# First group's context, keys and queries among the experts' blocks, the second group's fetches between the scalings

## The chip, the cores and the metric

The kernel runs on 1 core of one Trainium2 chip. The metric is the device time of one execution in microseconds (us). Matrix work is done by TensorE (PE), element-wise work by VectorE (DVE), ScalarE (ACT) and GpSimd (POOL); SP issues most of the transfers.

## What is computed

Two layers on `x` and `ctx`, both (32, 128, 128) f32. Cut to what matters:

```python
x = x + L0_xattn(layernorm(x), ctx)            # gated attention, 8 heads of 16
t = layernorm(x)                                # 4096 tokens of 128
top_vals, top_idx = top_k(t @ gate_w, 2)        # each token goes to 2 of 8 experts
x = x + sum_k softmax(top_vals)[k] * relu(t @ w1[top_idx[k]]) @ w2[top_idx[k]]
q, k, v = layernorm(x) @ w_q, ctx @ w_k, ctx @ w_v      # 16 heads of 64
x = x + softmax(q k^T / 8) v @ w_o
x = x + L1_ffn(layernorm(x))                    # a small MLP per unit, 64 units of 16
```

## The kernel before, in words

The 32 batch entries are 8 groups (`NG`) of 4 entries (`G`), 512 tokens each. One program with an order of its own for every engine, written out by hand, and semaphores between them. Three stages follow each other.

**Tokens.** For each group: gated attention, layer norm, choice of two experts, and on POOL eight indirect transfers (`send`, L574) that put the rows of the group into `routed`, a DRAM tensor with one region per expert. The sends of the last two groups (16 of them) still run when the next stage is under way.

**Experts.** 23 blocks (`NB`) of 512 rows. The first 8 (`E0`) are the first 512 rows of each expert, the rest come from a table that DVE computes meanwhile (`block_table`). Block i has four steps (`u = 4i + c`). On PE: `up(u)` (three matmuls for a product of f32 precision, L1626 to L1628), `down(u - 3)` in the same form, at c = 1 `tokens(i + 1)` (four transposes, L1632, into bank TB0), at c = 0 `turn_out(i - 2)` (four transposes into bank TB1). ACT makes the high part of each operand, DVE (or POOL for the weights from block 8 on) the low part. SP's order per block is `load_block(i)` (two weight loads of 256 KB, L452 and L453, and the rows `xs`, L456, each with waits), then for i = 1 to 4 `fill_tails(i - 1)` (L419: wait for `tails_ready`; two zero fills of 256 KB), at i = 8 the loads of two groups' context (`load_ctx`, L465), and `store_block(i - 4)` (L460). `load_block(8)` waits for all sends before it issues anything. Outputs go to `yout` in DRAM.

**Attention.** Steps K, two for each entry M = K // 2. Group g needs: `context(g)` (transposes, PE), its high part (ACT L984) and low part (DVE L1483); projections `proj J`, each three matmuls and one copy by ACT (L969), J % 8 < 4 keys, otherwise queries; eight `fetch` transfers of expert rows on POOL (L633), `combine` (L640, L644, L648) which makes `x2`, `moments2` (DVE L1124, L1128), `rsqrt` (POOL), `normalise2` (ACT L736), `query(g)` (transposes), high part (ACT L993), low part (DVE L1488). Per entry: `scores(M)` (L1866), row maxima (DVE L1459), exponentials (ACT L977), reciprocals (DVE L1464), `scale_probs` on POOL (L663, twice), transposes and their copies (L1469), `values`, `weighted` (L1943), `outputs1` (L1957). The banks TB0 and TB1 form a ring that projections, values, contexts, queries and outputs take in turn (`job`). Before the first scores the loop runs K = -16 to -1: `context(0)` at K = -15, keys J = 0 to 3 at K = -8 to -5, `query(0)` at K = -5, queries J = 4 to 7 at K = -4 to -1. `fetch(1, 0)` on POOL stands at K = -4 and waits until all blocks are stored; fetches stand before the scaling at even K and behind it at odd K.

## Time and profile before

| | us |
|---|---|
| median of 3 runs (925.82 to 934.65) | 925.92 |
| the profiled execution | 925.26 |
| its span, first to last instruction | 923.4 |
| PE busy | 836.5 (91%) |
| PE weight loads busy | 606.8 (66%) |
| DVE busy | 605.3 (66%) |
| ACT busy | 581.7 (63%) |
| POOL busy | 457.3 (50%) |

The page has 40 slices of the span, 23 us each. PE's share is nine tenths or more in most of them; it is low in the slices from 231 to 277 us (change from the tokens to the experts) and drops once more where the attention begins. The clock granted to TensorE is 1.2 GHz (0.50) in the tokens' stage and 2.4 GHz (1.00) later, with dips at the changes of stage. "Idle before" in a timeline is the time an engine stood still in front of an instruction, and the name behind the arrow is what ended that.

### The profile page before, as it was taken

Reading aid. Unit: us, or ns where it says so; the run is one execution under the profiler, and the core shown is the slowest. Engines: PE = TensorE matmul, PEld = TensorE weight load, DVE = VectorE, ACT = ScalarE, POOL = GpSimd, SP = SyncE. Lnnn points to the kernel's source line nnn. Section 1 sums busy time; section 2 is a strip of 40 time slices with the busy share of each in tenths; the row PEclk is TensorE's granted clock in tenths of the full one; section 3 lists DMA queues with packets and bytes.
Section 4 is the critical chain, followed back from the end, with each engine's and each line's share of the span. In section 5 each row is a group of like instructions: output and inputs, shape, how many; then the busy total and the mean of one; then the engine's idle time right before and its main releaser. Section 6 shows DMA issues by size and latency. Waiting matters only on the chain.

```text
span 923.4 us, 18833 instructions
## 1 busy us (share of the span) xinstructions
PE 836.5 (91%) x6221; PEld 606.8 (66%) x6221; DVE 605.3 (66%) x1531; ACT 581.7 (63%) x1868; POOL 457.3 (50%) x503
## 2 busy tenths in 40 slices
PE   2699989999369699997899999999999999999996
PEld 1345544544247588885687777777777777777774
DVE  3566877676747575663476767667676676666774
ACT  3566655554337466664666677776867768677664
POOL 3234567655432235572555646366474564743341
PEclk9987775555569899998999999999999999999999
DMA  6201110000246536651100000010100101000000
GB/s 176 102 13 47 38 44 29 21 21 21 89 136 200 149 126 180 175 160 63 30 5 18 5 12 14 4 41 5 32 16 5 38 7 29 19 2 13 1 13 23
DMA packets 51520, 49.03 MB, mean 53 GB/s; under 512 B 8272, under 2 KB 37984, under 8 KB 51424
## 3 DMA queue, kind: packets, MB, share of 16 engines
q1 hardware_dynamic: 47328, 39.44, 14.2%
q0 software_dynamic: 4096, 8.40, 3.1%
q8 instruction: 50, 0.82, 0.4%
q14 instruction: 46, 0.38, 0.1%
HBM read 31.04 MB, written 16.78 MB: 52 GB/s over the span
## 4 chain that ended last, share of the span: by engine, by line
PE 57%; DVE 4%; issue 2%; ACT 1%; DMA 1%; SPq 0%; POOL 0%; DVEq 0%
PE bank L1632 10%; PE pair L1866 7%; PE bank L1943 7%; PE bank L1626 7%; PE bank L1957 6%; PE bank L1628 6%; PE bank L1627 6%; DVE fzone L1474 2%; PE bank L1917 2%; PE pair L1626 2%; PE pair L1628 2%; PE pair L1627 2%; PE bank L1925 1%; DMA fzone<-routed 1%; PE bank L1932 1%
## 5 line engine op out<-in xcount | busy, mean ns | idle before, releaser
L977 ACT ACTIVATE fzone<-pair,fzone 128x128 f32<-128x128 f32 x512 | 182.1, 383 | 79.8 <-DVE fzone L1459 79.8
L663 POOL TENSOR_TENSOR fzone<-fzone 128x512 f32<-128x512 f32 x128 | 132.9, 1040 | 148.8 <-DVE fzone L1464 148.2
L1632 PE MATMUL bank<-ident,fzone 128*128 128x128 f32 x884 | 146.8, 292 | 38.9 <-ACT fzone L736 17.6
L1632 PEld LDWEIGHTS bank<-ident,fzone 128*128 128x128 f32 x884 | 108.5, 149 | 78.6 <-ACT fzone L736 20.6
L977 ACT ACTIVATION_READ_ACCUMULATOR fzone<-pair,fzone 128x1 f32 x512 | 114.3, 223 | 0.0
L574 POOL DMA_INDIRECT routed<-fzone,idx x64 | 65.5, 1023 | 94.1 <-issue 82.9
L1469 DVE COPY fzone<-bank 128x512 f32<-128x512 f32 x128 | 88.4, 691 | 27.6 <-PE bank L1632 26.6
L1422 DVE SCALAR_TENSOR_TENSOR rzone<-bank,rzone 128x512 fp32r<-128x512 f32 x92 | 63.4, 691 | 59.7 <-ACT rzone L918 59.1
L1459 DVE TENSOR_REDUCE fzone<-pair 128x4 f32<-128x512 f32 x128 | 82.3, 685 | 19.8 <-PE pair L1866 19.7
L633 POOL DMA_INDIRECT fzone<-yout,gidx x64 | 62.7, 980 | 63.0 <-issue 46.9
L918 ACT ACTIVATE rzone<-bank 128x512 fp32r<-128x512 f32 x92 | 55.0, 597 | 49.6 <-PE bank L1628 49.4
L1162 DVE TENSOR_TENSOR fzone<-pair,fzone 128x512 f32<-128x512 f32 x64 | 44.2, 690 | 60.4 <-ACT fzone L795 41.9
L969 ACT ACTIVATE fzone<-bank 128x512 f32<-128x512 f32 x128 | 77.2, 603 | 9.0 <-PE bank L1628 5.4
L1696 PE MATMUL pair<-fzone 32*128 32x256 f32 x256 | 74.2, 588 | 3.8 <-DVE fzone L1162 3.5
L1866 PE MATMUL pair<-fzone 64*128 64x128 f32 x1024 | 74.4, 285 | 0.7 <-issue 0.7
L1943 PEld LDWEIGHTS bank<-fzone 128*64 128x64 f32 x1024 | 54.6, 137 | 28.1 <-DVE fzone L1474 15.4
L1943 PE MATMUL bank<-fzone 128*64 128x128 f32 x1024 | 70.0, 279 | 1.9 <-issue 0.6
L1016 ACT ACTIVATE fzone<-bank,f_cols 128x512 f32<-128x512 f32 x56 | 43.6, 778 | 43.5 <-PE bank L1917 43.5
L1866 PEld LDWEIGHTS pair<-fzone 64*128 64x128 f32 x1024 | 62.2, 187 | 12.0 <-issue 10.6
L1957 PE MATMUL bank<-wo,fzone 128*128 128x128 f32 x512 | 67.9, 276 | 0.4 <-DVE fzone L1479 0.4
L1479 DVE COPY fzone<-bank 128x512 f32<-128x512 f32 x64 | 43.9, 685 | 31.5 <-PE bank L1943 31.3
L1957 PEld LDWEIGHTS bank<-wo,fzone 128*128 128x128 f32 x512 | 62.2, 192 | 0.8 <-DVE fzone L1479 0.8
(301 smaller groups left out, 1844.0 us busy)
## 6 DMA issues: line engine op xcount, KB each, us to landing
fzone<-in_L_ffn_w_dram SPq DMA_DIRECT2D x46, 256.0 KB, 3.0
fzone<-routed SPq DMA_DIRECT2D x23, 256.0 KB, 4.0
yout<-fzone SPq DMA_DIRECT2D x23, 256.0 KB, 4.2
routed<-fzone SPq DMA_DIRECT2D x17, 256.0 KB, 3.3
fzone<-in_ctx_dram SPq DMA_DIRECT2D x16, 256.0 KB, 3.2
fzone<-in_x_dram SPq DMA_DIRECT2D x8, 256.0 KB, 3.0
out_dram<-fzone SPq DMA_DIRECT2D x7, 256.0 KB, 2.4
routed<-fzone,idx POOLq DMA_INDIRECT x64, 2.3
```

Source lines behind the costliest of these rows:

```text
L663: gp.tensor_tensor(pr[Q % 4], pr[Q % 4], pm[Q % 4][:, 2, :].unsqueeze(2).to_broadcast([P, HQ, P]), ALU.mult).then_inc(p_ready.sem, 1)
L969: sc.activation(dst[:, J % 4, :], ring("proj", J), ACT.Copy).then_inc(ring_free[bank_of("proj", J)], 1)
L977: last = sc.activation(pr[Q % 4][:, c, :], ABANK[i][:, P * c:P * c + P], ACT.Exp, bias=m[:, 0, c:c + 1], accum_out=m[:, 1, c:c + 1])
L1459: v.reduce_max(pm[(2 * M + i) % 4][:, 0, :], heads4(ABANK[i]), AX, negate=True).then_inc(a_max.sem, 1)
L1469: v.tensor_copy(flat(pts[i]), PTB[:, :]).then_inc(pts_ready.sem, 1)
L1626: pe.matmul(o, lh, rh, start=start, stop=False)
L1627: pe.matmul(o, lh, rl, start=False, stop=False)
L1632: last = pe.transpose(dst[:, P * b:P * b + P], src[:, b, :], ident[:])
L1696: last = pe.matmul(pair[:, i, 0:2 * P], cT[g % 2][part, b, :], qm[g % 2][part, b].rearrange("p h i -> p (h i)"), start=True, stop=True)
L1866: last = pe.matmul(ABANK[i][:, P * c:P * c + P], qt[U % 2][part, c, cols], kt[U % 2][part, c, cols], start=True, stop=True)
L1943: last = pe.matmul(dst[D1 * i:D1 * i + D1, P * c:P * c + P], vv[M % 3][:, 2 * c + i, :], pts[i][:, c, :], start=True, stop=True)
L1957: last = pe.matmul(HACC[:, P * b:P * b + P], ot[M % 2][:, c, :], wo[:, HQ * half + c, :], start=(M % NM == 0 and c == 0), stop=(half == 1 ...
```

## The change

**On SP** `fill_tails(i)` moves one block later (behind `load_block(i + 2)`). At block 8 the two context loads come first, behind a wait for the tails alone, then the wait for the table, the weights' loads, and only before the rows `xs` the wait for all sends.

**On PE** `context(0)` is made at block 7, c = 0, in bank HB; at block 7, c = 1, between `up(29)` and `tokens(8)`, the eight key projections of the first group (J 0 to 3 and 8 to 11) in the banks TB0 and HB in turn, each of which ACT copies (`keys_first`), and `tokens(8)` waits for all eight copies. `query(0)` is made at block 22, c = 3, in HB; ACT normalises for it at blocks 21 and 22. The last `turn_out(22)` moves into the attention loop at K = -3 and into HB, so the ring's first jobs are queries J = 4 and 5.

**Second group.** Its fetches stand at K = -1 to 6, each behind `scale_probs(K)`, `combine` at K = 7 and 8 (before: 4 and 5), `moments2(1)` at K = 9 (7), `rsqrt` at K = 10 (8), `normalise2(1)` at K = 11 (9), `query(1)` at K = 13 (11). Query projection J = 20 stands right behind `query(1)` in K = 13 (before: K = 12), J = 21 and 22 at K = 14, J = 23 at K = 15. The later groups are as before.

The diff, cut to its core:

```diff
+        KEYS_0 = [0, 1, 2, 3, 8, 9, 10, 11]
+        KBANK = [TB0, HB]
+        turn_of = {J: i for i, J in enumerate(KEYS_0 + [J for J in range(NJ) if J not in KEYS_0])}
+        SECOND = 13
+        def query_step(g):
+            return SECOND if g == 1 else 11
+        def projections(K):
+            if SECOND - 1 <= K <= SECOND + 2:
+                return {SECOND + 1: [K + 7, K + 8], SECOND + 2: [K + 8]}.get(K, [])
+            J = K + 2 * AHEAD
+            return [J] if 0 <= J < NJ and J not in KEYS_0 else []
...
                 if i == E0:
+                    sp.wait_ge(tails_filled, 16 * E0)
+                    load_ctx(0)
+                    load_ctx(1)
                     sp.wait_ge(table_ready, 1)
-                    sp.wait_ge(tails_filled, 16 * E0)
-                    for g in range(NG - 3, NG):
-                        sp.wait_ge(sent[g % 3].sem, sent[g % 3].at(g // 3))
...
                 if i < E0:
                     first_rows_sent(i)
+                elif i == E0:
+                    for g in range(NG - 3, NG):
+                        sp.wait_ge(sent[g % 3].sem, sent[g % 3].at(g // 3))
                 sp.dma_start(xs[i % 2], rows.rearrange("o (p c) d -> p (o c) d", p=P)).then_inc(r_in[i % 2].sem, 16)
...
-                if 1 <= i <= E0 // 2:
-                    fill_tails(i - 1)
-                if i == E0:
-                    load_ctx(0)
-                    load_ctx(1)
+                if 2 <= i < E0 // 2 + 2:
+                    fill_tails(i - 2)
...
+                if f == 0:
+                    n = K + 1 if -1 <= K <= 8 else 12 if K == 10 else -1
-                if K % 2 == 0 and 1 <= f + 1 < NG:
+                if K % 2 == 0 and 1 < f + 1 < NG:
                     prepare(f + 1, n)
                 if 0 <= K < NJ:
                     scale_probs(K)
-                if K % 2 == 1 and 1 <= f + 1 < NG:
+                if (K % 2 == 1 or f == 0) and 1 <= f + 1 < NG:
                     prepare(f + 1, n)
...
+            def keys_first(J):
+                act.wait_ge(u_done.sem, u_done.at(turn_of[J]))
+                sc.activation(kt[J // 8][:, J % 4, :], KBANK[turn_of[J] % 2], ACT.Copy).then_inc(keys_0, 1)
...
                 if c == 0 and i + 1 < NB:
                     weight_high(i + 1)
+                if i == E0 - 1 and c == 0:
+                    context_high(0)
+                if i == E0 - 1 and c == 1:
+                    for J in KEYS_0:
+                        keys_first(J)
...
+            def key_first(J):
+                i, cols = turn_of[J], slice(P * (4 * (J // 8) + J % 4), P * (4 * (J // 8) + J % 4) + P)
+                if i == 0:
+                    pe.wait_ge(split_low, 3)
+                    pe.wait_ge(low_0, 1)
+                    pe.wait_ge(xsl_ready.sem, xsl_ready.at(E0 - 1))
+                pe.wait_ge(keys_0, max(i - 1, 0))
+                split(KBANK[i % 2], w_hi[1][:, cols], w_lo[1][:, cols], flat(cTh[0]), flat(cTl[0]),
+                      True, True).then_inc(u_done.sem, 1)
...
             tokens(0)
-            for u in range(FC * NB + FC + 1):
+            for u in range(FC * NB + 3):
                 i, c = u // FC, u % FC
                 if u < FC * NB:
                     up(u)
+                if i == E0 - 1 and c == 0:
+                    context_first()
+                if i == E0 - 1 and c == 1:
+                    for J in KEYS_0:
+                        key_first(J)
+                    pe.wait_ge(keys_0, len(KEYS_0))
                 if c == 1 and i + 1 < NB:
                     tokens(i + 1)
                 if 3 <= u < FC * NB + 3:
                     down(u - 3)
+                if i == NB - 1 and c == 3:
+                    query_first()
                 if c == 0 and i >= 2:
                     turn_out(i - 2)
...
+                    if K == -3:
+                        turn_out(NB - 1)
...
+                        elif k == query_step(g + 1):
                             query(g + 1)
+                    if K == SECOND:
+                        project(K + 7)
```

## Rows read from the trace of the kernel before

**Rows 1.** Stretches: us; busy us of PE, PEld, DVE, ACT, POOL; clock; DMA share; GB/s.

```profile
375.00:400.00 25.00, 25.00 (x126) 20.68 (x126) 15.27 (x24) 16.69 (x33) 13.73 (x13) 1.00 0.59 172
...
425.00:450.00 25.00, 18.25 (x93) 12.60 (x92) 5.96 (x11) 12.29 (x34) 7.40 (x8) 0.86 0.17 52
```

**Rows 2.** The waits of the DMA queue of SP between 225 and 330 us.

```profile
SPq L419 <- DVE fzone L1275: 16.8, 1, 16.8
```

**Rows 3.** Timelines of SP, then of DVE: start, us, engine, line, out<-in, [idle before <-releaser].

```profile
267.57 0.34 SPq L452 DMA_DIRECT2D fzone<-in_L_ffn_w_dram  x1
...
255.81 0.69 DVE L1393 TENSOR_TENSOR rzone<-fzone,rzone 128x512 fp32r<-128x512 f32 x1
```

**Rows 4.** Timeline of PE in the experts' stage.

```profile
272.67 1.12 PE L1632 MATMUL bank<-ident,fzone 128*128 128x128 f32 x4 [6.07 <-DMA fzone<-routed]
...
300.82 0.60 PE L1632 MATMUL bank<-ident,fzone 128*128 128x128 f32 x4
...
307.45 0.60 PE L1632 MATMUL bank<-ident,fzone 128*128 128x128 f32 x4
...
321.55 1.12 PE L1632 MATMUL bank<-ident,fzone 128*128 128x128 f32 x4 [7.28 <-DMA fzone<-routed]
...
330.66 0.60 PE L1632 MATMUL bank<-ident,fzone 128*128 128x128 f32 x4
```

**Rows 5.** Timeline of POOL over the sends; transfers by SP's queue (packets, MB), 258 to 312 us.

```profile
259.11 0.96 POOL L574 DMA_INDIRECT routed<-fzone,idx  x1 [1.78 <-issue]
...
296.98 0.96 POOL L574 DMA_INDIRECT routed<-fzone,idx  x1 [3.50 <-issue]
...
310.92 1.32 POOL L574 DMA_INDIRECT routed<-fzone,idx  x1 [1.79 <-PE bank L1628]
...
q1 hardware_dynamic: 6624, 7.87, 47.9%
```

**Rows 6.** Chain of waits before block 8's tokens; then landings of the tokens' loads.

```profile
310.92 2.61 DMA routed<-fzone,idx
...
316.09 5.41 DMA fzone<-routed
...
DMA to landing us min/median/max: 2.8/3.1/5.4
```

**Rows 7.** The trace by short stretches, columns as in Rows 1.

```profile
316.00:318.00 2.00, 0.00 (x0) 0.00 (x0) 0.00 (x0) 0.00 (x0) 0.00 (x0) 0.76 0.96 256
...
430.00:432.00 2.00, 1.12 (x3) 0.96 (x4) 0.69 (x1) 0.01 (x1) 0.47 (x1) 0.50 0.57 159
...
308.20:310.90 2.70, 2.70 (x14) 2.21 (x13) 2.08 (x4) 1.69 (x5) 0.93 (x1) 1.00 0.08 24
```

**Rows 8.** Timeline of PE from the experts' end into the attention.

```profile
427.22 0.66 PE L1632 MATMUL bank<-ident,fzone 128*128 128x128 f32 x4 [0.69 <-ACT fzone L923]
...
438.71 0.47 PE L1626 MATMUL bank<-rzone,wq_h 128*128 128x512 f32 x1 [1.50 <-DVE rzone L1488]
...
440.33 0.50 PE L1626 MATMUL bank<-rzone,wq_h 128*128 128x512 f32 x1
...
442.73 1.16 PE L1866 MATMUL pair<-fzone 64*128 64x128 f32 x16 [0.73 <-issue]
...
448.09 1.16 PE L1866 MATMUL pair<-fzone 64*128 64x128 f32 x16
...
454.80 1.16 PE L1866 MATMUL pair<-fzone 64*128 64x128 f32 x16
...
461.31 1.16 PE L1866 MATMUL pair<-fzone 64*128 64x128 f32 x16
```

**Rows 9.** Timeline of POOL in the attention's first steps.

```profile
446.46 1.03 POOL L663 TENSOR_TENSOR fzone<-fzone 128x512 f32<-128x512 f32 x1 [1.75 <-DVE fzone L1464]
...
458.38 1.90 POOL L640 TENSOR_TENSOR fzone<-fzone,wts 128x1024 f32<-128x1024 f32 x1 [1.62 <-DMA fzone<-yout,gidx]
...
463.59 1.27 POOL L648 TENSOR_TENSOR fzone<-fzone,x 128x512 f32<-128x512 f32 x1
```

More of the change, by code:

```diff
@@ L309, in build @@
                 job["val", M] = len(job)
-            if 0 <= K + 2 * AHEAD < NJ:
-                job["proj", K + 2 * AHEAD] = len(job)
-            if k == 1 and 0 <= g + 1 < NG:
+            for J in projections(K):
+                job["proj", J] = len(job)
+            if k == 1 and 0 < g + 1 < NG:
                 job["ctx", g + 1] = len(job)
@@ L671, in prepare @@
             def prepare(g, n):
-                if n < 8:
+                if 0 <= n < 8:
                     fetch(g, n)
@@ L929, in expert_rows, with context_high, query_high, queries_first @@
                 sc.activation(flat(yo[i % 2]), TB1[:, :], ACT.Copy).then_inc(yo_ready.sem, 1)
+            def context_high(g):
+                act.wait_ge(ca_turned.sem, ca_turned.at(g))
+                act.wait_ge(v_done.sem, v_done.at(NM * (g - 1) - 1))
+                sc.activation(flat(cTh[g % 2]), turned("ctx", g), ACT.Copy).then_inc(cth_ready.sem, 1)
+            def query_high(g):
+                act.wait_ge(xg_turned.sem, xg_turned.at(g))
+                act.wait_ge(u_done.sem, u_done.at(NK * g - 1))
+                sc.activation(flat(x3h), turned("query", g), ACT.Copy).then_inc(x3h_ready.sem, 1)
+            def keys_first(J):
+                act.wait_ge(u_done.sem, u_done.at(turn_of[J]))
+                sc.activation(kt[J // 8][:, J % 4, :], KBANK[turn_of[J] % 2], ACT.Copy).then_inc(keys_0, 1)
+            def queries_first(b):
+                act.wait_ge(ln_rstd[2].sem, ln_rstd[2].at(0))
+                last = sc.activation(xg[:, b, :], x2[0][:, b, :], ACT.Identity, bias=nbias[2][:, b:b + 1],
+                                     scale=rstd[2][:, b:b + 1])
+                if b == G - 1:
+                    last.then_inc(xg_ready.sem, 1)
             head_outputs(NG - 1, G - 1)
@@ L988, in normalise2 @@
                 normalise(2, g, x2[g % 2], xg, xg_ready)
-            def query_high(g):
-                act.wait_ge(xg_turned.sem, xg_turned.at(g))
-                act.wait_ge(u_done.sem, u_done.at(NK * g - 1))
-                sc.activation(flat(x3h), ring("query", g)[:, :], ACT.Copy).then_inc(x3h_ready.sem, 1)
             def normalise3(g):
@@ L1048, in _ @@
                         exponentials(M, 0)
-                    if 0 <= K + 2 * AHEAD < NJ:
-                        projected(K + 2 * AHEAD)
+                    for J in projections(K):
+                        projected(J)
                     if 0 <= M < NS:
@@ L1053, in _ @@
                 else:
-                    if 0 <= K + 2 * AHEAD < NJ:
-                        projected(K + 2 * AHEAD)
+                    for J in projections(K):
+                        projected(J)
                     if 0 <= u < NG:
@@ L1834, in _ @@
                     down(u - 3)
+                if i == NB - 1 and c == 3:
+                    query_first()
                 if c == 0 and i >= 2:
@@ L2016, in _ @@
                         inner(u, c)
-                    if 0 <= K + 2 * AHEAD < NJ:
-                        project(K + 2 * AHEAD)
+                    for J in projections(K):
+                        project(J)
                     if 0 <= M - 1 < NS:
@@ L2027, in _ @@
                         values(M)
-                    if 0 <= K + 2 * AHEAD < NJ:
-                        project(K + 2 * AHEAD)
+                    for J in projections(K):
+                        project(J)
+                    if K == -3:
+                        turn_out(NB - 1)
                     if 0 <= u < NG:
```

84 lines of the change are left out of this document (52 added, 32 removed).

## The prediction

> **What bounds the kernel now.** I read the page first (PE busy 91% of the span), then the stretches, to see where the missing 9% lies. In the experts' middle PE is busy 25.00 of 25 us; at the change to the attention it is busy 18.25 of 25 us, at a mean clock of 0.86 [rows 1]. So where PE is full, work that is moved costs what it costs, and only idle time and time at the low clock can be won. Next I read PE's timeline for idle times of over 1 us. In the experts' stage there are two, each before a block's tokens and each ended by a load of `routed` rows: 6.07 us before `tokens(2)` and 7.28 us before `tokens(8)` [rows 4]. The second change of stage runs from the end of `down(91)` (427.22 - 0.69 = 426.53) to the first scores at 442.73: 16.2 us [rows 8]. Then the waits behind these. Before block 2, SP stood 16.8 us in `fill_tails` for `tails_ready` [rows 2], and issued block 2's loads only at 267.57 [rows 3]. Before block 8 stands the last send: it starts at 310.92, lands 2.61 us later, SP spends 2.56 us on table values and the weights' loads, and the rows land 5.41 us after their issue [rows 6].
> Each pause also costs clock: with PE idle the granted clock fell to 1.2 GHz (mean 0.76 in 316 to 318), and it is 0.50 again in 430 to 432, behind several short pauses [rows 7].
>
> **Part 1: tails one block later.** `load_block(2)` no longer queues behind the wait for the tails. What it still waits for is there by 256.5: the low part of block 0's weights starts at 255.81 and takes 0.69 us [rows 3]. So the rows of block 2 land before 266.60 (272.67 - 6.07), and the 6.07 us go. With them goes the low clock behind them: from 272.67 to 300.82 are four blocks, 28.15 us; at the pace of 300.82 to 307.45 (6.63 us a block) they would be 26.52, so 1.63 us more [rows 4]. Block 7 then comes 6.07 + 1.63 = 7.7 us earlier: `up(29)`, which ended at 321.55 - 7.28 = 314.27, ends at 306.57. What is late next is block 3's load: SP is now behind the tails there, but it can issue at about 267.4, as block 2's load did at 267.57 before, and that one landed in time for 272.67; block 3's tokens are due at 266.6 + 6.63 = 273.2. Cost nothing, bound 1 us.
>
> **Part 2: context and keys before `tokens(8)`.** The context's four transposes take 0.4 us on PE (0.60 with their drain [rows 4]). Before the first key the high part (ACT) and the low part (DVE) must be there; the like wait for the queries was 1.50 us [rows 8], and `up(29)` covers about half of it: 0.8 us. A pair of projections through two banks, each copied by ACT, takes 440.33 - 438.71 = 1.62 us [rows 8]; eight keys take 6.5 us, and the last copy, for which `tokens(8)` waits, 0.8 us. PE is thus free for `tokens(8)` at 306.57 + 0.4 + 0.8 + 7.3 = 315.1. Behind the wait for the eight copies PE has `tokens(8)` and `down(26)`, which nobody needs sooner than block 8's rows; behind the copies on ACT stands only `tokens_high(8)`, which needs `tokens(8)` anyway.
>
> **Part 3: what then releases `tokens(8)`.** The sends. Their 16 starts from 259.11 to 310.92 are 3.45 us apart on average, at least 0.96 + 1.79 = 2.75 and at most 0.96 + 3.50 = 4.46 [rows 5]. They don't wait for blocks, so blocks that come earlier don't hasten them. SP's queue moved 7.87 MB in that time [rows 5], 30 transfers of 256 KB; over the shortest distance the sends lost 51.81 - 15 x 2.75 = 10.6 us, 0.35 for each transfer. Now block 8's two weight loads, two contexts and one or two stores fall into it, while block 2's three leave it: three more, 1.0 us, and the last send starts at 311.9. Bounds: 310.92 (no effect) and 313. It lands 2.61 later; SP has its table values and weights behind it and issues the rows at 314.6. They now travel alone: 2.8 us, the shortest in this stage, bound 5.41 [rows 6]. `tokens(8)` starts at 317.5, bounds 316.4 and 321, against 321.55. PE idles 2.4 us there rather than 7.28.
> The Trainium skill (SBUF, "Who interferes with whom") has another cause for slow sends: POOL writes their descriptors, and a DVE instruction that holds the shared port keeps it out. By that rule more SP transfers would not delay the sends and the last would start at 310.92, 1 us less in the sum. The trace is against it: from 308.2 to 310.9 DVE is busy 2.08 of 2.70 us, DMA 0.08, and that send comes at the short distance [rows 7].
>
> **Part 4: to the end of the experts.** From `tokens(8)` to the end of `down(91)` were 426.53 - 321.55 = 104.98 us. In it lies the low clock after the pause: 321.55 to 330.66 is 9.11 us, 2.48 over a block's 6.63 [rows 4]. Without it 102.5, and 0.4 for `query(0)`: the end is at 317.5 + 102.5 + 0.4 = 420.4. The normalising for it on ACT (1.6 us over four steps) fits into ACT's idle time (busy 16.69 of 25 [rows 1]).
>
> **Part 5: into the attention.** Behind `down(91)` stand now J 4, 5, the four transposes of `turn_out(22)` (0.4), J 6, 7. With 0.81 a projection the last starts after 0.81 + 0.81 + 0.4 + 0.81 = 2.8 us, and the scores 1.6 us behind it, as before (442.73 - (440.33 + 0.81)) [rows 8]: 4.4 us instead of 16.2. First scores at 424.8 instead of 442.73: 17.9 us won.
>
> **Part 6: the first entries.** Between the first scores lie 5.36, 6.71 and 6.51 us [rows 8], and 6.51 is the pace from there on. Keys J 8 to 11 are gone from entries 0 and 1, 3.2 us of PE's work. But the loop from scores over maxima and exponentials holds these entries: entry 0 loses only a copy of ACT (4.9), entry 1 falls to 5.8. Won 1.4, not 3.2.
> The fetches are indirect transfers like the sends, at least 2.75 us apart [rows 5]; with a scaling (1.03 [rows 9]) between them POOL uses that time, and a step is 3.25 us (half of 6.51), so they fit. `scale_probs` no longer waits behind a fetch pair; since PE turns the probabilities later anyway, that wins nothing.
> Then three things come late. x2 is made by `combine` at K = 7 and 8, 1.90 and about 2.6 us (twice 1.27) [rows 9], each behind a scaling. The first scaling of an entry starts 446.46 - 442.73 = 3.7 us after its scores, so the last part ends about 3.7 + 1.0 + 2.6 = 7.3 us after those of entry 4. DVE stands at K = 9 in `moments2(1)` for it, about 1.2 us of work, and behind it are queued `head_rows1(3)`, the row maxima of entry 5 and the copy that PE needs for its next transposes: PE loses 1.7 us. In K = 13 projection 20 follows `query(1)` at once and waits for both parts: the entry takes about 8.3 us instead of 6.51 although it has one projection less. Entry 7 has one more: 0.8. Sum: entry 5 1.0 (1.7, less the transposes of `query(1)`, which left it), entry 6 1.8, entry 7 0.8, less 1.4: 2.2 us lost. Bounds: 0 (all hidden) and 5.
>
> **Part 7: clock.** Two places may let it fall again: the 2.4 us before `tokens(8)` and entries 0 and 1, where PE works less than half of 8 us. Each costs 1.6 to 2.5 us, as after the pauses before. Bounds 0 and 5; I take 1.5.
> The Trainium skill (TensorE: Matmul & The Clock Gate, "What's actually happening") says that the low rate is the default and activity releases it, so it is the pauses that cost; the trace agrees.
>
> **Sum.** 925.3 - 17.9 + 2.2 + 1.5 = 911.1 us. The profiled execution (925.26) is 0.7 below the median; the same offset may hold after.
>
> **Rivals.**
> (a) Block 2 doesn't come earlier, because its rows wait for sends of group 5 or DVE holds it. For it: no load of before shows that wait. Against it: group 5's sends lie before 259.11, where the last sixteen begin [rows 5], so they land 5 us before block 2's rows are due. Then keys run from 314.27: `tokens(8)` at 314.27 + 0.4 + 0.8 + 7.3 = 322.8, scores at 322.8 + 102.5 + 0.4 + 4.4 = 430.1; 12.6 won, 2.2 lost: 914.9 us. Chance 0.12.
> (b) Attention's start gives back more: both stalls at their upper bound and the clock falls in entries 0 and 1. 925.3 - 17.9 + 5 + 4 = 916.4 us. For it: DVE has work in queue at each place. Chance 0.17.
> (c) Slower: SP's loads of blocks 3 to 8 and the contexts press on the sends throughout, so that all come at the longest distance seen, 4.46. The last starts at 259.11 + 15 x 4.46 = 326.0, 14.1 us later than in Part 3, and the clock falls for certain (1.0 more): 911.1 + 14.1 + 1.0 = 926.2 us. It decides from a mean distance of 4.4 us (3.52 in the forecast and 13.2 / 15 more). For it: such distances occurred [rows 5]; against it: loads are only moved, hardly added. Chance 0.04.
> (d) The change does not do what it says: the keys merely change place, and of all of it only the 7.7 us of Part 1 stay, less the 2.2 of Part 6: 919.8. For it: PE is full elsewhere. Against it: 16.2 us of mostly waits and low clock lie between the stages. Chance 0.07.
> Forecast: 0.60.
>
> **Numbers.** Predicted 911.1. Low end: Part 3 at its lower bound (-1.1), no clock loss (-1.5), Part 6 at 0.5 (-1.7): 906.8. High end: (a) and (b) in, (c) out, (d) partly: 918.5. Within 1% is about what a measurement of this kernel can't tell from no change. The border is 916.7: forecast and (a), and half of (b), lie below it: 0.80 faster; the rest of (b) and (d) 0.16 the same; (c) 0.04 slower.
>
> **What would show it.** Right: no idle time before `tokens(2)`; block 2's loads issued at about 257; keys between 307 and 316; `tokens(8)` at about 317.5 with a DMA landing as its releaser; last send start at about 312; first scores at about 425; DVE idle before `moments2(1)` until x2 is there; PE idle 1 to 2 us before projection 20. Wrong: `tokens(8)` waiting for keys' copies, or sends that end after 315, or a clock of 0.5 in the first 15 us of the attention.

## The result

| | before | changed |
|---|---|---|
| median, us (19 runs each) | 931.85 | 921.03 |
| lowest to highest | 921.41 to 936.65 | 914.09 to 925.85 |
| profiled execution | 925.26 | 924.86 |
| its span | 923.4 | 923.1 |

The ratio of the runs is 0.9923 [0.9899, 0.9947]: 0.8% faster, within the 1% called no change. The two medians alone stand at 0.9884, outside that interval, so the gain is known only as 0.5 to 1.2%. Compared again beside e11 (6 and 11 runs) it was 920.85 against 931.02 us, ratio 0.9883 [0.9827, 0.9939]. I had forecast 911.1 us and a range to 918.5; both are too low. The traced execution of before (925.26 us) lies near the fast end of its runs, that of the changed kernel (924.86) near the slow end. The two spans are equal within 0.3 us, so neither the spans nor one trace against the other says what the change does; that has to be read by stages.

The stretches of the changed kernel that answer to [rows 1]:

```profile
375.00:400.00 25.00, 25.00 (x127) 20.69 (x126) 15.68 (x24) 16.63 (x32) 13.68 (x13) 1.00 0.58 179
425.00:450.00 25.00, 19.75 (x141) 15.30 (x141) 13.09 (x23) 14.55 (x49) 7.86 (x8) 1.00 0.20 61
```

PE's timeline of the changed kernel, from `tokens(0)` (first line) through `tokens(2)`, the first key, `tokens(8)`, `turn_out(21)` and the first two scores (those of before are in [rows 4] and [rows 8]):

```profile
263.90 1.09 PE L1685 MATMUL bank<-ident,fzone 128*128 128x128 f32 x4
...
275.67 0.60 PE L1685 MATMUL bank<-ident,fzone 128*128 128x128 f32 x4
...
316.89 0.47 PE L1679 MATMUL bank<-rzone,wk_h 128*128 128x512 f32 x1 [0.81 <-issue]
329.30 1.09 PE L1685 MATMUL bank<-ident,fzone 128*128 128x128 f32 x4 [5.81 <-issue]
...
432.59 0.66 PE L1685 MATMUL bank<-ident,fzone 128*128 128x128 f32 x4 [0.47 <-ACT fzone L950]
438.60 1.16 PE L1949 MATMUL pair<-fzone 64*128 64x128 f32 x16 [0.73 <-ACT fzone L1026]
443.47 1.16 PE L1949 MATMUL pair<-fzone 64*128 64x128 f32 x16 [2.38 <-ACT fzone L1034]
```

The 6.07 us before `tokens(2)` [rows 4] are gone. The keys lie in what would be one pause with the 5.81 us that are left before `tokens(8)`. The scores follow `turn_out(21)`, which is still a part of the experts, by 6.0 us. But `tokens(0)` starts at 263.90, in before's trace at 254.69, in a stage that the change does not touch. So from here on times are counted from the start of `tokens(0)` and written with a plus:

| | tokens(2) | last send | tokens(8) | first scores | end of span |
|---|---|---|---|---|---|
| before | +17.98 | +56.23 | +66.86 | +188.04 | +668.71 |
| changed | +11.77 | +59.81 | +65.40 | +174.70 | +659.20 |
| forecast | +11.9 | +57.2 | +62.8 | +170.1 | +654.5 |

From `tokens(0)` on the changed kernel is 9.5 us shorter, where the forecast has 14.2. In this pair of executions the 9.2 us before `tokens(0)` take nearly all of it back.

SP's and POOL's lines of the changed kernel: block 2's weights, the two contexts, block 8's weights and rows, and the last send:

```profile
265.81 0.33 SPq L477 DMA_DIRECT2D fzone<-in_L_ffn_w_dram  x1
...
305.82 1.43 SPq L493 DMA_DIRECT2D fzone<-in_ctx_dram  x2
310.67 0.36 SPq L477 DMA_DIRECT2D fzone<-in_L_ffn_w_dram  x1
...
326.19 0.34 SPq L484 DMA_DIRECT2D fzone<-routed  x1
...
323.71 0.96 POOL L599 DMA_INDIRECT routed<-fzone,idx  x1 [1.80 <-issue]
```

The order is as meant: only the rows wait for the sends.

### The profile page after: what moved, and what is told of

Same layout as the page of the kernel before. It is cut to its first block, busy times and chain, and to the rows that moved or that the text cites. A ratio compares the mean times of both kernels' runs of the same rounds, so it can differ in the third digit from the quotient of the medians.

```text
span 923.1 us, 18830 instructions
## 1 busy us (share of the span) xinstructions
PE 836.6 (91%) x6221; PEld 605.6 (66%) x6221; DVE 609.1 (66%) x1531; ACT 582.0 (63%) x1868; POOL 458.2 (50%) x503
## 4 chain that ended last, share of the span: by engine, by line
PE 72%; DVE 9%; issue 8%; POOL 7%; ACT 2%; DMA 1%; SPq 0%; DVEq 0%; ACTq 0%; POOLq 0%
PE bank L1685 11%; PE bank L1679 7%; PE pair L1949 7%; PE bank L2024 7%; PE bank L1681 6%; PE bank L1680 6%; PE bank L2039 5%; PE bank L1739 2%; PE pair L1749 2%; PE pair L1679 2%; PE pair L1681 2%; PE pair L1680 2%; DVE fzone L1537 2%; PE bank L1998 2%; POOL routed L599 2%
## 5 line engine op out<-in xcount | busy, mean ns | idle before, releaser
L658 POOL DMA_INDIRECT fzone<-yout,gidx x64 | 62.9, 983 | 59.8 <-issue 42.7
L1749 PE MATMUL pair<-fzone 32*128 32x256 f32 x256 | 77.1, 605 | 4.1 <-DVE fzone L1211 3.9
L1026 ACT ACTIVATE fzone<-bank 128x512 f32<-128x512 f32 x120 | 72.3, 603 | 6.6 <-PE bank L1681 3.4
L1949 PEld LDWEIGHTS pair<-fzone 64*128 64x128 f32 x1024 | 62.1, 187 | 14.4 <-issue 10.6
```

The lines of the kernel that those rows point to most:

```text
L1749: last = pe.matmul(pair[:, i, 0:2 * P], cT[g % 2][part, b, :], qm[g % 2][part, b].rearrange("p h i -> p (h i)"), start=True, stop=True)
L1949: last = pe.matmul(ABANK[i][:, P * c:P * c + P], qt[U % 2][part, c, cols], kt[U % 2][part, c, cols], start=True, stop=True)
```

## Experiments: which part does what

e3, e5, e6, e7 and e12 were timed in one execution each: 927.09, 917.71, 930.26, 922.37 and 930.22 us, beside medians of before of 929.29, 929.96, 929.96, 929.96 and 931.02. Executions of one kernel on one chip lie up to 17 us apart, so these five times decide nothing, and what is said of these runs goes by their traces.

**e1_tails_only.** Before with one edit:

```diff
-                if 1 <= i <= E0 // 2:
-                    fill_tails(i - 1)
+                if 2 <= i < E0 // 2 + 2:
+                    fill_tails(i - 2)
```

> The kernel before with one edit: the tails are filled one block later. Times are counted from the start of tokens(0), since the stage before it lasted 254.69 us in one trace and 263.90 in the other with the same instructions. Theory A (the sends on POOL bound block 8): tokens(2) at +11.8 instead of +18.0, but the last send at about +57 as before, tokens(8) at +67, first scores at +188, end at +668.5: no gain. Theory B (the blocks bound it, as my Part 1 could be read): all from block 2 on 7.7 us earlier, end at +661.

Measured: 930.27 us against 929.29, ratio 1.0015 [0.9988, 1.0042]. `tokens(2)` at +11.78, last send +57.12, first scores +186.60, end +667.51. PE's line at `tokens(8)`:

```profile
322.68 1.12 PE L1632 MATMUL bank<-ident,fzone 128*128 128x128 f32 x4 [14.71 <-DMA fzone<-routed]
```

The pause before block 2 has moved behind block 7, where 7.28 us [rows 4] became 14.71: theory A. Alone this part wins nothing; `tokens(8)` (+66.59) hangs on the sends.

**e2_tails_undone.** The changed kernel with that edit undone.

> The changed kernel with the tails back at their old place. Theory A: tokens(2) at +18, up(29) ends at +59.6, the keys follow until +67.7 with PE hardly idle, tokens(8) at +68.1 and no fall of the clock there, so first scores at +175.8 and end at +660.3, 1 us later than the changed kernel (+659.2): nearly all that the earlier blocks won is waited away. Theory B: the 7.7 us are lost again, end at +667.

Measured: 921.85 against 929.29, ratio 0.9954 [0.9921, 0.9988]. `tokens(2)` +17.96, last send +59.04, `tokens(8)` +68.33, now behind the keys:

```profile
326.63 0.66 PE L1685 MATMUL bank<-ident,fzone 128*128 128x128 f32 x4 [0.69 <-ACT fzone L970]
```

L970 is the copy of the keys. First scores +175.62, end +660.60, as theory A has it. So the tails' place is needed only for the keys to end in time. By the traces it is worth 1 to 4 us (the changed kernel's end at +656.2 to +659.2); the changed kernel was not timed beside this one.

**e7_block8_behind_sends.** The changed kernel with the wait for the sends moved back ahead of block 8's weights:

```diff
                     sp.wait_ge(table_ready, 1)
+                    for g in range(NG - 3, NG):
+                        sp.wait_ge(sent[g % 3].sem, sent[g % 3].at(g // 3))
...
-                elif i == E0:
-                    for g in range(NG - 3, NG):
-                        sp.wait_ge(sent[g % 3].sem, sent[g % 3].at(g // 3))
```

(`load_ctx(1)` goes behind the block.)

> The changed kernel with the wait for the sends put back ahead of block 8's weights (and the second context behind that block), so that only the keys' place and the fetches are new. Theory A (part of what is won at tokens(8) is that its weights and contexts no longer queue behind the sends): the weights land 2 to 3 us after the last send's landing, ACT's copy of them holds the copy of the first context behind it in ACT's order, and the keys (7 to 8 us) run only after that; tokens(8) starts about 13 us after the last send instead of 5.6, and the first scores about 7 us later from the start of tokens(0) on (+182). Theory B (only the keys' place counts): tokens(8) stays 5.6 us after the last send.

PE's first key and `tokens(8)` in it:

```profile
319.87 0.76 PE L1679 MATMUL bank<-rzone,wk_h 128*128 128x512 f32 x1 [12.04 <-issue]
...
329.31 0.66 PE L1685 MATMUL bank<-ident,fzone 128*128 128x128 f32 x4 [0.69 <-ACT fzone L970]
```

`tokens(0)` started at 255.60, so `tokens(8)` is at +73.71, 18.7 us behind the last send (+54.97) and not 13; first scores +180.74 (expected +182), end +664.90. ACT stands still for 11.73 us until block 8's weights land, and the copy of the context, which the keys need, is queued behind its copy of them. The split of block 8's waits is what lets the keys use the pause; without it the first scores come 6 to 9 us later than in the changed kernel's traces (+171.4 to +174.7), as theory A has it.

**e6_fetches_as_before.** The changed kernel with the fetches back:

```diff
-                if f == 0:
-                    n = K + 1 if -1 <= K <= 8 else 12 if K == 10 else -1
-                if K % 2 == 0 and 1 < f + 1 < NG:
+                if K % 2 == 0 and 1 <= f + 1 < NG:
                     prepare(f + 1, n)
...
-                if (K % 2 == 1 or f == 0) and 1 <= f + 1 < NG:
+                if K % 2 == 1 and 1 <= f + 1 < NG:
```

> The changed kernel with the second group's eight fetches back at their old places on POOL (two per pair of turns, beginning four turns before the first scaling), all else kept. Theory A (POOL's in-order queue: a fetch of 3 us ahead of a scaling holds the probabilities): the first scaling comes about 8 us later than in the changed kernel, so the first two entries take about 19 us instead of 10.6; in return x2 of the second group is ready in time, so entries 5 to 7 take about 21 instead of 25.6 us; from the first scores to the ninth about 59.5 us instead of 55.7. Theory B (the place of the fetches does not matter, the stall of entry 5 comes from DVE's and PE's own order): entries 0 and 1 take 10.6 us, and entries 5 to 7 stay at 25.6.

POOL's line of the first two scalings (they start 14.40 us after the first scores), and PE's of the first transposes:

```profile
449.55 2.04 POOL L688 TENSOR_TENSOR fzone<-fzone 128x512 f32<-128x512 f32 x2
```

```profile
450.64 1.11 PE L1683 MATMUL bank<-ident,fzone 128*128 128x128 f32 x4 [9.46 <-POOL fzone L688]
```

Entries 0 and 1 take 4.87 and 16.53 us where the changed kernel has 4.87 and 5.73: 10.8 us lost, 2.4 more than expected; five fetches lie ahead of the first scaling. Entries 5 to 7 take 23.5 us where 21 were expected, and not for x2, which is ready at 467.6, 8.4 us before the scores of entry 5. DVE comes to `moments2(1)` only later and without a wait:

```profile
466.32 1.28 POOL L673 TENSOR_TENSOR fzone<-fzone,x 128x512 f32<-128x512 f32 x1
475.00 0.86 DVE L1171 BATCH_NORM_STATS2 stats<-fzone 128x6 f32<-128x128 f32 x4
```

So with x2 in time the changed kernel's order still costs 3.3 us over the 20.2 of before, and only what exceeds 23.5 (2.1 us in its first trace) can be x2's lateness. Had the fetches not been moved, the earlier start of the attention would have run into them; in before that start was late enough to hide them. My forecast said of the scaling's place ahead of the fetches "that wins nothing"; here it is worth 10.8 us.

**e3_more_stores.** The changed kernel with ten more stores of 256 KB (from x1 into a spare tensor), two behind the load of each of the blocks 3 to 7.

> The changed kernel with ten more transfers of 256 KB on SP (two behind the loads of each of the blocks 3 to 7, from SBUF to a DRAM tensor that nobody reads). Theory A (SP's transfers stretch the sends, 0.35 to 0.5 us each): last send at +63.3 to +64.8 instead of +59.8, tokens(8) at +69 to +70.5, end at +663 to +664.5. Theory B (POOL and DVE alone set the sends' distance): last send at +59.8, end as the changed kernel.

Last send +61.30, 1.5 us later than in the changed kernel's own trace, 4.3 later than in the executions at +57 (below): 0.15 to 0.43 us for each transfer. The latter are the nearer match, since in them the first of the last 17 sends starts as early as here (+1.30 to +1.48, here +1.39). Theory A was counted from +59.8 and so put the send too late, but from +57 the 4.3 us are within its 3.5 to 5. The direction holds. `tokens(8)` is at +66.87, the end at +660.62.

Two more readings point the same way. In e7 block 8's weights and the second context are issued behind the last send, and the last 17 sends are 3.36 us apart on average, against 3.46 to 3.60 in the changed kernel's traces and 3.74 here. And in the changed kernel's first trace the distance goes with the transfers (one of the longest distances between two sends, then the last two; columns as in [rows 1]):

```profile
302.88:307.70 4.82, 4.80 (x21) 3.63 (x20) 3.69 (x8) 3.79 (x8) 0.96 (x2) 1.00 0.78 213
315.43:318.19 2.76, 1.95 (x9) 1.24 (x7) 2.01 (x4) 0.95 (x3) 0.96 (x1) 1.00 0.11 33
318.19:320.95 2.76, 2.76 (x11) 1.55 (x10) 0.00 (x0) 2.07 (x4) 0.96 (x1) 1.00 0.07 24
```

With DVE busy for 2.01 us or not at all the distance is the same 2.76 us; with a DMA share of 0.78 it is 4.82. The Trainium skill (SBUF — State Buffer, "Who interferes with whom") has DVE on the shared port as the cause. No run here changed DVE's work alone, and busy time does not say which instructions held the port, so that cause is not excluded, neither here nor by the row that the prediction had against it.

## Experiments: what is left on the path

**e5_filler_before_tokens8.** The changed kernel's clock before `tokens(8)` and behind it:

```profile
326.00:328.00 2.00, 0.00 (x0) 0.00 (x0) 0.00 (x0) 0.00 (x0) 0.00 (x0) 0.57 0.23 31
328.00:330.00 2.00, 0.70 (x4) 0.73 (x5) 0.00 (x0) 0.00 (x0) 0.00 (x0) 0.50 0.74 242
...
332.00:334.00 2.00, 2.00 (x8) 1.60 (x7) 0.38 (x1) 0.60 (x1) 0.00 (x0) 0.72 0.67 227
```

PE stands still, the granted clock goes to its lower level (0.50, 1.2 GHz) and comes back only in 332 to 334. The edit:

```diff
                     pe.wait_ge(keys_0, len(KEYS_0))
+                    for _ in range(20):
+                        pe.matmul(HB, w_hi[1][:, 0:P], flat(cTh[0]), start=True, stop=True)
```

> The changed kernel with 20 extra 128x512 matmuls into the free bank between the keys' last copy and tokens(8); their result is not used. In the trace of the changed kernel PE stands still for 5.81 us there, and tokens(8) and what follows run at half the clock (granted 0.50 to 0.57) until about 333. Theory A (the pause itself drops the clock, and the drop costs the up(32) to down(34) stretch): the idle time before tokens(8) becomes 1 to 2 us, tokens(8) does not come earlier or later against the last send (5.6 us after it), and from tokens(8) to the first scores 107.6 us pass instead of 109.3. Theory B (those 109.3 us are bound by ACT's and DVE's copies, not by PE's clock): 109.3 us stay, and only the clock column changes.

```profile
321.71 4.93 PE L1912 MATMUL bank<-rzone,wk_h 128*128 128x512 f32 x20 [0.69 <-ACT fzone L970]
326.48 0.60 PE L1685 MATMUL bank<-ident,fzone 128*128 128x128 f32 x4
```

From `tokens(8)` to the first scores: 107.17 us, against 109.30 in the changed kernel (and 108.92 in e11, where the pause was 2.87 us). The low rate costs 1.7 to 2.1 us, as theory A has it. But the filler was sized by the long pause and ended 2.6 us after the rows were there, so this kernel gave back what it had won (first scores +172.23, against +171.41 in e11).

**e4_second_chain.** The stall of entry 5 in the changed kernel, on POOL, DVE and PE:

```profile
461.71 0.98 POOL L658 DMA_INDIRECT fzone<-yout,gidx  x1 [0.96 <-issue]
465.49 1.90 POOL L665 TENSOR_TENSOR fzone<-fzone,wts 128x1024 f32<-128x1024 f32 x1 [1.72 <-DMA fzone<-yout,gidx]
469.69 1.28 POOL L673 TENSOR_TENSOR fzone<-fzone,x 128x512 f32<-128x512 f32 x1
```

```profile
471.00 0.87 DVE L1173 BATCH_NORM_STATS2 stats<-fzone 128x6 f32<-128x128 f32 x4 [3.27 <-POOL fzone L673]
```

```profile
472.92 1.98 PE L2039 MATMUL bank<-wo,fzone 128*128 128x128 f32 x8 [1.72 <-DVE fzone L1542]
...
485.23 0.47 PE L1679 MATMUL bank<-rzone,wq_h 128*128 128x512 f32 x1 [1.50 <-DVE rzone L1491]
```

The last fetch lands late, `combine` waits 1.72 us for it, DVE waits 3.27 for x2 ahead of all that PE needs next, and PE stands still. Not all of the 3.27 costs time: in e5 DVE waits 1.91 us and in e6 not at all, and entry 5 takes 7.87 and 7.92 us. The edit moves what waits, not what it waits for:

```diff
-        SECOND = 13
+        SECOND = 12
...
+                return {13: [20, 21], 14: [22], 15: [23]}.get(K, [])
...
                     if 0 <= M < NS:
                         row_scale(M, 0)
+                    if K == 10:
+                        moments2(1)
```

(with `query(1)` and its parts in K = 12 on all three engines).

> The changed kernel with the second group's chain re-ordered: moments2(1) behind the row scale in K = 10 instead of in K = 9, query(1) with its high and low parts in K = 12, projections 20 and 21 in K = 13, 22 in 14, 23 in 15. Theory A (what entries 5 to 7 lose is DVE standing in moments2(1) and PE standing before projection 20): entries 5, 6, 7 take 6.5, 6.9 and 6.6 us instead of 10.0, 8.4 and 7.2, end at +653.5, 5.6 us less than the changed kernel. Theory B (x2 comes late whatever the order): the wait moves on, 2 us won at most, end at +657.

Entries 5 to 7 took 7.09, 7.82 and 6.49 us, 21.4 in all (23.8 to 25.6 in the changed kernel's traces, 20.2 in before's), and PE's idle time before projection 20 is 0.23 us:

```profile
478.50 0.47 PE L1681 MATMUL bank<-rzone,wq_h 128*128 128x512 f32 x1 [0.23 <-DVE rzone L1489]
```

From the first scores to the end are 480.2 us, as in before (480.5), against 482.5 to 485.0 in the changed kernel: theory A in kind, with 2 to 5 us won by these traces. End +651.52, last send +57.06. 918.45 us against 929.29, ratio 0.9906 [0.9866, 0.9946]; the changed kernel was not timed beside it, and its own ratio of 0.9923 lies within that interval.

**e9_chain_and_filler.** That, with a filler of 9.

> The second group's chain as in the fourth experiment (e4_second_chain) and 9 extra 128x512 matmuls (0.23 us each, results not used) before tokens(8), where 20 ended 2.6 us too late in e5_filler_before_tokens8. Theory A (stall of entries 5 to 7 and clock after the pause add up): from tokens(0) on tokens(8) at +62.5, first scores at +169.7 (107.2 from tokens(8)), end at +650; 18.5 us under before's 668.7, and a median 15 us or more under before's. Theory B (the two gains have one cause, or the filler's gain is only that of a longer busy time): end at +651.5 or more.

920.50 against 931.02, ratio 0.9890 [0.9845, 0.9935], no better than the changed kernel beside it (920.85). Its trace: entries 5 to 7 21.4 us, but last send +59.31, `tokens(8)` +64.72 and behind 2.44 us of idle time, end +653.39. A filler of fixed length fits one phase of the sends and not the other.

## Experiments: why executions differ

**e11_after_again** and **e12_before_again** are the two kernels, unchanged.

> The changed kernel once more, unchanged, on the same chip as the others of this call. Theory A (the last send at +59.81, and the 10.0 us of entry 5, belong to that one execution; four variants that share its code had +57.06, +56.87, +57.24 and 7.1 to 7.9 us): last send at +56.9 to +57.3, tokens(8) at +62.5, first scores at +171.2, entries 5 to 7 23.5 us, end at +653.5, whatever tokens(0)'s own start is. Theory B (the later send is a property of this program): +59.8, and end at +659.

> The kernel before once more, unchanged. From tokens(0) on it should again take 668 us within 1.5. Theory A (when PE's rate rises for the first time is a matter of the execution, not of the program): 37 or 62 us, and tokens(0) starts at 254.7 or near 264; 62 would show it. Theory B (it belongs to the changed program): 37 us again, tokens(0) at 254.7 within 2.

| | tokens(0) at | last send | tokens(8) | first scores | entries 5 to 7 | end |
|---|---|---|---|---|---|---|
| changed, again | 262.34 | +56.83 | +62.49 | +171.41 | 24.9 | +656.36 |
| before, again | 263.83 | +56.08 | +65.72 | +184.20 | 20.2 | +664.67 |

Two things come out. First, before's `tokens(0)` is at 263.83 this time, 9.1 us later than in the trace on which I forecast: theory A of e12. PE's groups of decays and outputs between 40 and 60 us (columns: line, count, busy us, mean ns), in before's first trace,

```profile
L1696 PE MATMUL pair<-fzone 32*128 32x256 f32 x40 | 7.2, 423 | 0.2
L1707 PE MATMUL bank<-fzone 128*32 128x128 f32 x88 | 4.7, 285 | 0.0
```

in before again,

```profile
L1696 PE MATMUL pair<-fzone 32*128 32x256 f32 x28 | 10.2, 685 | 0.0
L1707 PE MATMUL bank<-fzone 128*32 128x128 f32 x56 | 4.6, 422 | 0.0
```

and in the changed kernel:

```profile
L1749 PE MATMUL pair<-fzone 32*128 32x256 f32 x28 | 10.2, 685 | 0.0
L1760 PE MATMUL bank<-fzone 128*32 128x128 f32 x56 | 4.6, 422 | 0.0
```

The same instructions take 685 instead of 423 ns, so fewer are done, though PE is busy throughout and the granted clock stands at 1.00 in all three stretches. (It is not 0.50 in the whole of the tokens' stage, as said at the start: in before's first trace it reads 1.00 until 61 us, 0.67 to 0.76 from there to 150, and 0.50 behind.) In every trace without an early filler PE starts with the long durations; they give way to the short ones at 37 to 39 us or only at 61 us and later. With the early rise `tokens(0)` came at 254.69 (before), 256.09 (e1), 258.30 (e2) and 255.60 (e7), with the late one at 261.4 to 265.2 (seven of the nine traces of the changed kernel and its variants so far, one of three of before and its variant). The late rise occurs with both kernels, and three against nine traces don't tell whether one has it more often.

Second, the last send of the changed kernel has two places. In four traces (changed again, e4, e5, e6) it starts at +56.8 to +57.2, and the last 17 sends are 3.46 to 3.49 us apart; in seven (its first, e2, e8, e9, e10, e14, e15) it starts at +59.0 to +59.8, the first of the 17 starts 0.5 to 0.9 us later against `tokens(0)`, and they are 3.55 to 3.60 us apart. Before has 3.37 to 3.44 us in three traces. So `tokens(0)` meets the train of sends at another place from execution to execution, and the first trace of the changed kernel has the later one, which is the more frequent here. Theory A of e11 holds for the sends and misses entries 5 to 7 (24.9 us, not 23.5).

**e8_early_filler** and **e10_small_early_filler** fill PE's two pauses near 18 and 26 us:

```diff
+            def filler(count):
+                for _ in range(count):
+                    pe.matmul(HB[0:32, :], wgx[:, 0].rearrange("p r h -> p (r h)"), flat(xhT), start=True, stop=True)
...
                             gates(f)
+                            if f == 0:
+                                filler(24)
...
+                        if n == 1:
+                            filler(20)
                         if 0 <= n < NG:
                             queries(n)
```

(3 and 4 in e10).

> The changed kernel with 44 extra matmuls (32x512, results not used) in PE's two pauses of 6.1 and 5.2 us near 18 and 26 us of the span. In the changed kernel's trace PE's matmuls take their long durations (0.66 us for eight of 128x128) until 62.5 us and their short ones (0.43) after that; in the trace of before the short ones begin at 37.2 us; and the first x1 comes 9.4 us later, as does tokens(0). Theory A (PE's low rate from 37 to 62 us is what makes the tokens' stage 9 us longer, and whether it ends at 37 or at 62 hangs on how busy PE was shortly before): the short durations begin by 37 us at the latest, tokens(0) starts at 252 to 258 instead of 263.9, the rest from tokens(0) on keeps its 659 us, and the median is up to 9 us lower than the changed kernel's 921. Theory B (something else of the changed program delays that stage, and the durations only go with it): tokens(0) stays at 263 to 266.

937.53 us against 929.96, ratio 1.0084 [1.0043, 1.0125]: I had sized it wrong. The kernel's own matmuls with 32 output partitions write four strips in turn, eight of 128 columns in 0.43 us; mine write one strip, 512 columns each:

```profile
18.38 22.84 PE L1800 MATMUL bank<-fzone 128*32 128x512 f32 x48
```

Each of the 24 is two passes, 22.84 / 48 = 0.48 us a pass. So this run says nothing about theory A.

> The changed kernel with 3 and 4 extra matmuls (32x512, 0.87 us each at the full rate, 1.7 at the low one) in PE's two early pauses, where 44 of them took 40 us in e8_early_filler (they do not run side by side as the four 32-row ones there do; the rate rose near 22 us in them, by their durations). Theory A (the moment at which PE's short durations begin hangs on how busy it was just before): they begin by 37 us in every execution, tokens(0) starts near 254 to 256, and the median is 2 to 6 us under the unchanged changed kernel's of the same call, with less scatter. Theory B (the moment has another cause): 37 or 62 us as without the filler, and no gain.

914.51 us against 931.02, ratio 0.9826 [0.9774, 0.9878], 6.3 us under the changed kernel beside it, but scattered from 908.50 to 923.79. Its trace is that of the slowest of its six executions. The short durations are there at 24.75 us (0.33 us for a transpose that takes 0.48 without the filler), are gone again at 33.8, and after a second short spell are gone from 41 to 61; `tokens(0)` at 261.85:

```profile
24.75 0.33 PE L1726 MATMUL bank<-ident,fzone 128*128 128x128 f32 x1 [2.79 <-DVE fzone L1197]
33.82 0.66 PE L1715 MATMUL bank<-fzone 128*32 128x128 f32 x8 [0.20 <-ACT fzone L779]
```

Theory A holds only by half: work in the pauses lifts the rate, it does not keep it.

The same filler in before (e13), in the changed kernel (e14, which is e10's kernel again on another chip), and with the reordered chain and a filler of 9 before `tokens(8)` (e15):

> Before with the 3 and 4 extra matmuls of e10_small_early_filler in PE's two early pauses. Theory A (that filler's gain comes from the tokens' stage and has nothing to do with the change): the median falls by about as much as there, 4 to 7 us under before's. Theory B (its gain there was chance, or hangs on the changed program): no gain, ratio within 0.3% of 1.

> The kernel of e10_small_early_filler again, beside before with the same filler. Theory A (the change gains 10 to 12 us wherever the clock's first rise falls): 10 to 12 us under e13_before_early_filler. Theory B (the forecast's 14.2 us was right and the rest was lost to chance in the tokens' stage): 13 to 16 us under it. In both, entries 5 to 7 take 23.4 to 25 us, and the first scores come 171 to 175 us after tokens(0).

> Early filler, filler of 9 before tokens(8), and the reordered chain of the second group. Theory A (what is won after tokens(0) shows in the median once the tokens' stage is alike): 2 to 4 us under e14_after_early_filler, entries 5 to 7 in 21.4 us, end 650 to 653 us after tokens(0). Theory B (it is given back): the same median as e14_after_early_filler.

| | median, us | ratio to before | tokens(0) at | tokens(8) | first scores | end |
|---|---|---|---|---|---|---|
| before, unchanged | 929.03 | | | | | |
| e13 | 926.82 | 0.9967 [0.9927, 1.0007] | 252.18 | +66.68 | +186.38 | +666.82 |
| e14 | 916.64 | 0.9868 [0.9818, 0.9919] | 258.65 | +64.36 | +173.61 | +656.15 |
| e15 | 913.80 | 0.9836 [0.9777, 0.9896] | 255.07 | +64.98 | +173.65 | +653.83 |

e13's line at 34 us shows the short duration earlier than any trace without the filler:

```profile
33.70 0.43 PE L1662 MATMUL bank<-fzone 128*32 128x128 f32 x8 [0.20 <-ACT fzone L752]
```

In these three the short durations hold from 34 us to 60, 39 and 60 us, and `tokens(0)` comes at 252.18, 258.65 and 255.07; in e10, where they were gone again by 41 us, it came at 261.85.

With the filler on both sides the change gains 926.82 - 916.64 = 10.2 us, which is theory A of e14 and not the 13 to 16 of theory B, though with 12 and 6 scattered runs the 13 is not excluded. The filler itself gives 2.2 us in before, less than the 4 to 7 expected and not certain (its interval reaches over 1). In the changed kernel it gave 6.3 us in e10; 916.64 is 4.4 under the changed kernel's first median, but in another comparison. e15 is 2.8 us under e14, as theory A says, with intervals that overlap, and its end is at +653.8 where 650 to 653 were expected. e15 and e10 are the fastest kernels of the study, 1.6 and 1.7% under before; between the two the runs don't decide.

## Why the prediction was wrong, point by point

Three traces of before (its first, e12, e13) stand against three of the changed kernel (its first, e11, e14), from `tokens(0)` on, where the early filler no longer counts. Means: end +666.7 and +657.2, so 9.5 us won, near the medians' 10.8, 10.2 and 10.2. Forecast was 14.2. The error of 9.9 us (921.0 against 911.1) is thus of two nearly equal parts: the time of before that I set out from, and 4.7 us of the gain.

- **The base: the failed step.** The largest error, and not in any Part: the first term of the sum, "925.3", with "the same offset may hold after". I took 925.26 as the kernel's time and its offset of 0.7 us to a median of three as safe. The median is 929.03 to 931.85 in five sets of 11 to 25 runs: some 5 of the 9.9 us between 911.1 and 921.0. The traced execution was one with the early rise. It was 9.1 us ahead of e12 at `tokens(0)`, and at the end 5.0 (925.26 against 930.22). I had read the lower clock in the tokens' stage and never asked whether it is the same in every execution.
- **Part 1, right.** `tokens(2)` at +11.77 (forecast +11.9), without idle time.
- **Part 2, right.** The first key starts at 316.89 and the last ends at 323.5: 6.6 us for eight (6.5). The wait ahead of them was 0.81 us (0.8).
- **Part 3, right in mechanism, size off.** Sends bound `tokens(8)`. Their distance became 3.46 to 3.60 us over the last 17; the forecast's 1.0 us over before's 3.44 makes 3.50. From the last send to `tokens(8)` 5.59 us (5.6). But the last send's place was taken from one execution; the mean of `tokens(8)` is +64.1 against before's +66.4: 2.3 won, forecast 4.1. 1.8 us are missing. The pause before it was 5.81, 2.87 and 5.29 us, not 2.4.
- **Part 4, too high.** From `tokens(8)` to the first scores before took 121.18 us in the first trace, and 118.48 and 119.70 in the others (mean 119.8); the changed kernel takes 109.30, 108.92 and 109.25 (mean 109.2). 10.6 won, forecast 13.9: 1.4 us because the first trace is the longest of three, 1.9 because the changed kernel still has the low clock that I charged in Part 7.
- **Part 5, right.** The first query projection, right behind `down(91)`, starts at 434.47, the scores at 438.60: 4.1 us (4.4), in place of 16.2.
- **Part 6.** Entries 0 and 1 as forecast: 4.87 and 5.73 (4.9, 5.8). Entry 6 8.39 (8.3), entry 7 7.20 (7.3). Entry 5 10.01, 9.34 and 8.17 us in the three traces (8.2). What failed is "the last part ends about 3.7 + 1.0 + 2.6 = 7.3 us after those of entry 4": I had x2 bound by the scalings alone. The last fetch starts at 461.71, and `combine` can start only 3.8 us later (3.7 in the second trace); x2 is there 8.8 us after entry 4's scores. In e14 it can start after 2.6 us, and entry 5 costs what I said. That is in part luck: I charged its excess to x2, and in e6, where nothing waits for x2, entry 5 takes 7.92. From the first scores on the mean loss is 3.5 us, with 2.2 and 1.5 (Part 7) forecast.
- **Part 7, right.** 1.7 to 2.1 us (1.5) at the first of its two places, behind the pause before `tokens(8)` (e5). At the second, the attention's start, the clock stayed at 1.00 in the three traces of the changed kernel; it fell in e3, e7 and e10, where entry 1 takes 7.66, 7.66 and 7.45 us and not 5.73.

In one line: 1.8 (sends) + 3.3 (Part 4) + 1.3 (Part 6) - 1.5 (the clock, charged already) = 4.9 us, against 14.2 - 9.5 = 4.7 missing.

Of the rivals, (a) is out: block 2's weights were issued at 265.81, 1.9 us after `tokens(0)`, and nothing waited. (b) is nearest in mechanism: it priced the start of the attention at 9 us of losses, 3.5 came. Nearest in number is (d) with 919.8, by chance. (c) is out (at most 3.60 us where it needed 4.4). (d) is out by e1: without the keys' move the tails' move is worth nothing, and with it the pause between the stages shrinks by 12 us. What I had no rival for is that the trace's own execution was not typical, and that was half the error. The 0.80 for faster by over 1% failed for the other half: a wrong base moves both kernels and leaves the ratio alone, but 14.2 us of 925 are 1.5%, the 9.5 to 10.8 that came are 1.0 to 1.2%, and the ratio of the runs says 0.8.

What stays open: why PE's first rise comes at 37 or at 62 us in the same program; whether the changed kernel has the late one more often; why the sends are 0.1 us further apart in some executions; why entry 5 takes 7.9 us with x2 in time; and how much a transfer on SP's queue costs a send.

## What to carry to other kernels

One trace is one execution: before a forecast in per cent of a whole program, look for a stage whose durations for equal instructions differ from what they are elsewhere, and do the sum as a difference from a fixed mark in the program, not from time zero. A pause that ends with a train of transfers moves when you hasten what lies before it; fill it (here with keys), and split the wait so that only the load that needs the train waits for it. When a stage is brought forward, look at what on an in-order queue was hidden by its lateness: here five fetches ahead of the first scaling cost 10.8 us in e6.

## What the runs showed of the hardware

- PE's matmuls ran with their long durations (0.66 us for eight of 128x128, 685 ns for one of 32x256) from the first instruction until 37 to 62 us (87 to 89 in e4 and e9), while the record of the granted clock says 1.00 all through. The duration of a repeated instruction shows the rate; the clock column does not show this first stretch. With extra matmuls in PE's early pauses the short durations were there at 25 us (e10, e13, e14, e15), and in the last three again at 34. The Trainium skill (TensorE: Matmul & The Clock Gate, "What's actually happening") says that low is the default until activity releases it; that agrees with these rows.
- Indirect fetches start 3.0 to 3.1 us apart even with a scaling of 1.05 us between them (but for the first two, 3.39), and 2.9 to 3.1 apart back to back in e6: the scaling is free there.
- Indirect sends start 2.76 us apart where the DMA share is 0.07 to 0.11, and up to 4.8 us apart where it is 0.78 (changed kernel's first trace).
- `combine` could start 2.6 us after the second group's last fetch in some traces and 3.8 in others. One program traced twice (e10 and e14) shows 3.4 and 2.6; between the changed kernel's first trace and e14 it is 3.8 and 2.6, and one entry of the attention is 10.0 or 8.2 us long.
